# A transformer layer on eight cores: value weights in four pieces under four token tiles, key weights by head, roots on GpSimd, reordered loads, and an earlier entry to the down projection

### What does this kernel compute?

```python
h = layernorm(x)
q, k, v = h @ wq.T, h @ wk.T, h @ wv.T        # 16 query heads, 4 key/value heads of 128
mask = (j <= i) & ((j < 4) | (j >= i - 255))  # sink of 4 tokens, window of 256
p = exp(s - max(s)) * mask;  a = p / maximum(sum(p), 1e-9)
x = x + (a @ v) @ wo.T
g = layernorm(x)
x = x + ((silu(g @ gate.T * gs) * (g @ up.T * us)) @ down.T) * ds   # 5632 wide, ternary weights
```

### What was edited?

Four token tiles are loaded first and transposed before the value products are finished; their value products run in four quarters of the contraction, in four PSUM banks, each quarter behind its own quarter of the value weights. Key weights come in four loads, one per head, and key products stand one or two heads at a time between the token tiles. The root and reciprocal of both layer norms are `pow` on GpSimd instead of a ScalarE square root and a VectorE reciprocal. The sum of the softmax is bounded from below by an own VectorE instruction ahead of the reciprocal. Loads of query and down weights are issued in another order. The first gate products wait for the banks that they write one by one, and the down projection starts without the last pair's hidden products, which it waits for in the last step of its first phase.

```diff
+    def keys_at(i):
+        if i in (4, 5):
+            return ((0, i - 4),)
+        if i in (6, 7):
+            return ((0, i - 4), (1, i - 6))
+        if i in (8, 9):
+            return ((1, i - 6),)
+        if 10 <= i < 18:
+            return (((i - 2) // 4, (i - 2) % 4),)
+        return tuple((4, hc) for hc in range(4)) if i == 18 else ()
+    def v_bank(i):
+        return 4 + i if i in (2, 3) else 2 + i % 2
     # TensorE, first stage
-        for i in range(5):
-            a_transposes(i)
-            a_values(i)
-        a_transposes(5)
-        for i in range(6, NBT + 1):
+        for i in range(2):
+            a_transposes(i)
+        pe.wait_ge(m_wv[0], 16)
+        for i in range(2):
+            a_values(i, range(4))
+        for i in range(2, 4):
+            a_transposes(i)
+        for i in range(2, 4):
+            a_values(i, range(4))
+        for part in range(1, 4):
+            pe.wait_ge(m_wv[part], 16)
+            for i in range(4):
+                a_values(i, range(4 * part, 4 * part + 4))
+        a_transposes(4)
+        for i in range(5, NBT + 1):
             if i < NBT:
                 a_transposes(i)
             a_values(i - 1)
-            if i == 7:
-                a_keys(0)
-            if (i - 3) % 4 == 0:
-                a_keys((i - 3) // 4)
+            for G, hc in keys_at(i - 1):
+                a_keys(G, hc)
     # TensorE, first gate quartet
-            if q == 0 and sp == 0:
-                pe.wait_ge(v_x1, 64)
+            if Q == 0:
+                pe.wait_ge(v_x1, 61)
             ...
             gu_phase(Y, xS2[sp], T2, True)
+            if Q == 0:
+                pe.wait_ge(v_x1, 62)
             ...
+            if Q == 0:
+                pe.wait_ge(v_x1, 64)
             gu_phase(Z, xS1[sp], T1, True)
     # TensorE, down projection
+                if n == 0 and g == 10 and G % 2 == 0:
+                    pe.wait_ge(v_h, 4 * (NPAIR * (G // 2 + 1) - 1) + 1)
             ...
-                    pe.wait_ge(v_h, 4 * NPAIR * (sp + 1))
+                    pe.wait_ge(v_sum5, 5 * (NQ * (sp + 1) - 1))
+                    pe.wait_ge(a_si, 4 * NPAIR * (sp + 1) - 3)
+                    pe.wait_ge(v_h, 4 * (NPAIR * (sp + 1) - 1))
     # VectorE
-            dve.wait_ge(a_sd, i + 1)
-            dve.reciprocal(rs, sd).then_inc(v_rs1, 1)
-            dve.wait_ge(v_rs1, i + 1)
+            dve.wait_ge(p_r1, i + 1)
             ...
             dve.wait_ge(a_exp, 2 * (p + 1))
+            dve.tensor_scalar_max(st_sum[i], st_sum[i], 1e-9).then_inc(v_sm, 1)
+            dve.wait_ge(v_sm, p + 1)
             dve.reciprocal(st_rec[i], st_sum[i]).then_inc(v_pn, 1)
     # SyncE, token loads
-            if 2 <= i <= 3:
-                sp_.wait_ge(m_wv[i - 2], 16)
+            if i == 4:
+                sp_.wait_ge(m_wv[2], 16)
+            if i == 5:
+                sp_.wait_ge(m_wv[3], 16)
     # GpSimd
-        for i in range(2):
-            pool.dma_start(out=wvt_sb[:, 8 * i:8 * i + 8, :], in_=dwvt[:, 8 * i:8 * i + 8, :],
+        for i in range(4):
+            if i < 2:
+                pool.wait_ge(m_y[(1, 3)[i]], 16)
+            pool.dma_start(out=wvt_sb[:, 4 * i:4 * i + 4, :], in_=dwvt[:, 4 * i:4 * i + 4, :],
                            max_dma_last_dim=8192).then_inc(m_wv[i], 16)
+        def ln1_rsqrt(i):
+            ...
+            pool.tensor_add(ve, var, cst_sb[0:rw, 1:2]).then_inc(p_v1, 1)
+            pool.wait_ge(p_v1, i + 1)
+            pool.tensor_tensor(rs, ve, cst_sb[0:rw, 3:4], ALU.pow).then_inc(p_r1, 1)
             ...
+        for i in range(NBT):
+            if 5 <= i < 9:
+                pool.wait_ge(m_y[i % 4], 16 * (i // 4 + 1))
+                pool.dma_start(out=wkt_sb[:, i - 5], in_=dwkt[i - 5], max_dma_last_dim=8192
+                               ).then_inc(m_wk[i - 5], 16)
+            ln1_rsqrt(i)
+            if i == 12:
+                pool.dma_start(out=idb, in_=dide).then_inc(m_mask, 16)
+                for head in range(4):
+                    wq_load(head)
     # GpSimd, order of the query (wq) and down (d) loads in attention
-        4 5 d0 d1 6 d2 7 d3 d4 8 d5 d6 9 d7 d8 10 d9 11 d10 d11 12 14 13 d12 15 d13 d14 d15
+        4 5 d0 d1 d2 6 d3 7 d4 d5 8 d6 9 d7 d8 13 10 d9 d10 11 d11 12 14 d12 d13 15 d14 d15
     # GpSimd, second layer norm: the roots of all 16 tiles, the last six among the first weight loads
-        for t in range(T_POW):
+        for t in range(10):
             o_rsqrt(t)
             ...
+                if sp == 0 and q < 2:
+                    for t in ((10, 11, 12), (13, 14))[q]:
+                        o_rsqrt(t)
+                if sp == 0 and q == 2:
+                    o_rsqrt(15)
                 if sp == 0:
                     for u in range(D_ATT, 44):
-                        if d_quartet(u) == q:
+                        if d_quartet(u) == q - 1:
                             d_load(u)
```

More of the change, by code:

```diff
@@ L231, in build_nc @@
     m_const, m_gu = sem("m_const"), sem("m_gu")
-    m_wk, m_wv = sem("m_wk"), [sem(f"m_wv{i}") for i in range(2)]
+    m_wk, m_wv = [sem(f"m_wk{h}") for h in range(4)], [sem(f"m_wv{i}") for i in range(4)]
     m_idh = sem("m_idh")
@@ L249, in build_nc @@
     m_out = [sem(f"m_out{i}") for i in range(4)]
-    v_st, v_sg, a_sd, v_rs1, v_nb1, v_norm = (
-        sem("v_st"), sem("v_sg"), sem("a_sd"), sem("v_rs1"), sem("v_nb1"), sem("v_norm"))
+    v_st, v_sg, p_v1, p_r1, v_nb1, v_norm = (
+        sem("v_st"), sem("v_sg"), sem("p_v1"), sem("p_r1"), sem("v_nb1"), sem("v_norm"))
     a_norm = sem("a_norm")
@@ L265, in build_nc @@
     t_o, v_x1, v_bn, v_ag = sem("t_o"), sem("v_x1"), sem("v_bn"), sem("v_ag")
-    a_sd2, v_rs, v_nb, a_xn = sem("a_sd2"), sem("v_rs"), sem("v_nb"), sem("a_xn")
+    v_nb, a_xn = sem("v_nb"), sem("a_xn")
     v_us, v_xs, t_xt, a_xt = sem("v_us"), sem("v_xs"), sem("t_xt"), sem("a_xt")
-    a_dg = sem("a_dg")
+    a_dg, v_sm = sem("a_dg"), sem("v_sm")
     v_t, t_ph, a_sn, v_sum5 = sem("v_t"), sem("t_ph"), sem("a_sn"), sem("v_sum5")
@@ L292, in a_rows @@
         return SINK if b == LAST else 128
+    def keys_at(i):
[8 more added lines that the diff above has]
+        return tuple((4, hc) for hc in range(4)) if i == 18 else ()
+    K_ORDER = [k for i in range(NBT) for k in keys_at(i)]
+    def v_bank(i):
+        return 4 + i if i in (2, 3) else 2 + i % 2
     def a_dest(b):
@@ L316, in wq_slot @@
     def wq_slot(head):
-        return head % 4 if head < 4 or head > 11 else head % 2
+        return head if head < 4 else head % 2 if head < 12 else (0, 2, 3, 1)[head - 12]
     def wq_uses(head):
@@ L403, in build_nc @@
     T_FIRST = 3
-    T_POW = 3
     def store(eng, e):
@@ L461, in a_transposes, with a_values @@
                 k.then_inc(t_tr, 1)
-        def a_values(i):
+        def a_values(i, part=range(DC)):
             b = TILES[i]
             rw = a_rows(b)
-            pe.wait_ge(a_tr, 2 * (i + 1))
-            if i >= 2:
-                pe.wait_ge(a_v, i - 1)
-            for dc in range(DC):
[L470 to L487, removed]
@@ L490, in _ @@
-        for i in range(5):
-            a_transposes(i)
-            a_values(i)
-        a_transposes(5)
-        for i in range(6, NBT + 1):
+            if part[0] == 0:
+                pe.wait_ge(a_tr, 2 * (i + 1))
+                if i >= 4:
+                    pe.wait_ge(a_v, i - 1)
+            for dc in part:
+                k = pe.matmul(ph(v_bank(i))[0:rw, :], lhsT=a_dest(b)[:, dc, :],
+                              rhs=wvt_sb[:, dc, :], start=(dc == 0), stop=(dc == DC - 1))
+            if part[-1] == DC - 1:
+                k.then_inc(t_v, 1)
@@ new lines, in a_keys @@
+        def a_keys(G, hc):
+            x, ng = (xgh, HALO + SINK) if G == 0 else (xg[G - 1], 512)
+            n = K_ORDER.index((G, hc))
+            if G == 0:
+                pe.wait_ge(m_wk[hc], 16)
+            if n >= 2:
+                pe.wait_ge(a_k, n - 1)
+            for dc in range(DC):
+                k = pe.matmul(ph(4 + n % 2)[:, 0:ng], lhsT=wkt_sb[:, hc, dc, :],
+                              rhs=x[:, dc, :], start=(dc == 0), stop=(dc == DC - 1))
+            k.then_inc(t_k, 1)
@@ L866, in o_scale @@
             mean, var, sd, rs, nb = (bag[t % 2][:, i:i + 1] for i in range(5))
[L867 to L872, removed]
+            dve.wait_ge(p_rs, t + 1)
             dve.tensor_scalar(nb, mean, rs, -1.0, ALU.mult, ALU.mult).then_inc(v_nb, 1)
@@ L1101, in _ @@
     def _(act):
[L1102 to L1106, removed]
         def ln1_apply(i):
@@ L1128, in v_copy, with k_copy @@
             act.copy(vs[0:rw] if b == LAST else vt[0:rw, :, b, :],
[L1129 to L1147, removed]
+                     ph(v_bank(i))[0:rw, :].rearrange("p (k h) -> p k h", k=NKV)).then_inc(a_v, 1)
+        def k_copy(G, hc):
+            n = K_ORDER.index((G, hc))
+            act.wait_ge(t_k, n + 1)
+            if G == 0:
+                sinks = ph(4 + n % 2)[:, HALO:HALO + SINK].unsqueeze(1)
```

(65 more changed lines are left out.)

### Where does the old version spend its time?

The page is one execution under the profiler, slowest core; times in us unless marked ns, Lnnn a source line. Parts: engine busy times, 40 slices in busy tenths (PEclk is TensorE's granted clock), DMA queues, the critical chain, the costliest instruction groups (busy, mean ns, idle before and its releaser), DMA issues.

```text
span 2421.4 us, 36280 instructions; the slowest of 8 cores (2407.4 to 2421.4 us)
## 1 busy us (share of the span) xinstructions
PE 2354.4 (97%) x11904; PEld 1110.7 (46%) x11904; DVE 1262.7 (52%) x2362; ACT 799.5 (33%) x1683; POOL 168.0 (7%) x244
## 2 busy tenths in 40 slices
PE   4999999899999999999999999999999999999998
PEld 2544555455444444444444444444444444444443
DVE  4432667678434676666765512166666666661212
ACT  3453778788332323232323000013333333310000
POOL 0000000000000000010100011020000000000101
PEclk9999999999999999999999999999999999999999
DMA  9630556594445799989964469885444444446885
GB/s 201 154 72 6 95 130 131 121 198 122 166 156 184 160 184 169 179 162 182 175 134 105 127 173 224 224 173 97 87 87 88 87 87 88 87 126 170 198 232 101
DMA packets 151411, 341.59 MB, mean 141 GB/s; under 512 B 18232, under 2 KB 57784, under 8 KB 147136
## 3 DMA queue, kind: packets, MB, share of 16 engines
q0 software_dynamic: 46192, 155.67, 38.8%
q1 hardware_dynamic: 102928, 179.42, 24.2%
q10 hardware_dynamic: 2112, 4.19, 0.5%
HBM read 396.32 MB, written 78.12 MB: 196 GB/s over the span
## 4 chain that ended last, share of the span: by engine, by line
PE 86%; DMA 8%; DVE 2%; issue 2%; ACT 1%; POOL 0%; DVEq 0%; SPq 0%; POOLq 0%; ACTq 0%
PE pb L632 35%; PE pb L706 21%; PE pb L529 9%; PE pb L513 9%; DMA dnsums<-dsum 4%; DMA wraw<-gt 3%; PE pb L485 3%; PE pb L472 3%; PE pb L551 2%; PE pb L565 1%; DMA wvt_sb<-wvt 1%; PE pb L718 1%; PE pb L457 1%; PE pb L584 1%; PE pb L587 1%
## 5 line engine op out<-in xcount | busy, mean ns | idle before, releaser
L632 PE MATMUL pb<-xh,wraw 128*128 128x512 f16 x2816 | 636.7, 379 | 0.0
L632 PE MATMUL pb<-xh,wsum 128*128 128x512 f16 x2112 | 485.0, 379 | 6.0 <-ACT ev L1284 4.8
L632 PEld LDWEIGHTS pb<-xh,wraw 128*128 128x128 f16 x2816 | 275.5, 98 | 332.0
L632 PEld LDWEIGHTS pb<-xh,wsum 128*128 128x128 f16 x2112 | 206.1, 98 | 256.8 <-issue 9.4
L706 PE MATMUL pb<-dring,h 128*128 128x512 f16 x1408 | 309.2, 382 | 4.0 <-DVE h L980 4.0
L513 PE MATMUL pb<-xg,wqb 128*128 128x512 f16 x1024 | 240.8, 383 | 1.7 <-ACT qao L1170 1.6
L529 PE MATMUL pb<-wot,qao 128*128 128x512 f16 x1024 | 227.6, 379 | 0.8 <-ACT qao L1208 0.8
L706 PEld LDWEIGHTS pb<-dring,h 128*128 128x128 f16 x1408 | 138.5, 98 | 173.1 <-issue 9.6
L706 PE MATMUL pb<-dring,hs 128*128 128x512 f16 x968 | 210.7, 379 | 0.0
L1284 ACT COPY ev<-pb 128x512 f32<-128x512 f32 x88 | 51.5, 586 | 417.9 <-PE pb L632 306.5
L529 PEld LDWEIGHTS pb<-wot,qao 128*128 128x128 f16 x1024 | 98.4, 98 | 112.7 <-issue 1.3
(11 more groups left out here) (132 smaller groups left out, 2464.8 us busy)
## 6 DMA issues: line engine op xcount, KB each, us to landing
dring<-dnsums SPq DMA_DIRECT2D x297, 256.0 KB, 4.1
wraw<-gt POOLq DMA_DIRECT2D x44, 1024.0 KB, 9.1
wraw<-ut POOLq DMA_DIRECT2D x44, 1024.0 KB, 8.5
draw<-dnt POOLq DMA_DIRECT2D x44, 512.0 KB, 7.2
dnsums<-dsum SPq DMA_DIRECT2D x44, 512.0 KB, 6.1
dnsums<-draw SPq DMA_DIRECT2D x44, 384.0 KB, 5.2
xb<-xo SPq DMA_DIRECT2D x32, 512.0 KB, 7.6
x1t<-xo SPq DMA_DIRECT2D x16, 1024.0 KB, 7.2
```

Of the source, the lines that this page charges most:

```text
L632: i = pe.matmul(ph(bank), lhsT=w[:, c, :], rhs=x[:, :, c, :], start=(first and c == 0), stop=(c == 7), skip_group_check=True)
```

### How fast was the old version?

| | |
|---|---|
| time, median of 3 | 2419.79 us (2418.59 to 2440.73) |
| profiled execution | 2422.99 us, span of its slowest core 2421.4 us |
| TensorE busy | 2354.4 us, 97% |
| VectorE, ScalarE, GpSimd busy | 1262.7, 799.5, 168.0 us |
| chain that ended last | TensorE 86%, DMA 8%, VectorE 2%, issue 2%, ScalarE 1% |

### Faster or slower?

The kernel now needs 1.0% less time.

The changed kernel takes 2407.1 us (2404.76 to 2410.76, 11 runs). Its ratio to the kernel before is 0.9896, 95% interval 0.9866 to 0.9926. The forecast was 2406 us. In most later executions of the kernel before the time was 2435 to 2447 us; in those whose cores are on record, pairs of cores had a mean granted clock of 0.980 to 0.985 over the span, against 0.992 or more on the others. Executions of over 2480 us, in which a whole die had a lowered clock (2499.2 us and more of the kernel before, 2484.22 us with the old load order, 2868.64 and 2879.15 us of the last kernel of the experiments), are left out of the comparisons and of the medians of the experiments. The profiled execution of before has no core at 0.81, so the two profiles can be compared core by core.

The account below looks back on a forecast made before the run. TensorE was taken to bound the kernel (97% of the span matmul), so gains come only from its 67 us idle. 9 + 4 + 4 - 3 = 14 us turns 2419.8 into about 2406 us, range 2394 to 2418.

Parts of the forecast that it names:

- the start: First 60 us, 32 us of TensorE lost: four tiles transposed and partly multiplied while weights land save 9 us, 4 to 13.
- Attention: Two TensorE waits for the softmax diagonal, 10.0 us in all: the moved loads were to take away 4 us.
- the new maximum: New VectorE maximum ahead of the reciprocal in each of 128 attention steps: mostly hidden, charged at 3 us.
- The two down projections: Start of both down projections: two waits for the last hidden product, 4.0 us together, were all to go.
- transfers then limit: At the start: four tiles and value weights need about 33 us of transfers; last quarter of the products ends near 38 us.
- strongest case against the change: Attention: maximum and its wait lengthen each of 128 steps by 0.2 us unhidden, 26 us against 14 + 3 gained: about 2429 us.

Follow-up runs that it names:

- the last kernel of the experiments: The changed kernel with the first layer norm's roots back on ScalarE and VectorE, new order of tiles, products and loads kept: 2400.66 us.

### Why the total was right and the start was wrong

**The total.** 2406 us was forecast and 2407.1 us measured, but that is luck, as errors cancelled. The start was to save 9 us and lost 2.4. Attention, with the new maximum, was to save 4 - 3 = 1 us, and its stretch shrank by 10.2. The two down projections were to save 4 us, and the stretches that hold their entries shrank by 5.7.

**The main cause** of the gain over an execution of the kernel before with no lowered clock (12.7 us in the time, 13.6 us in the mean span) is the order of the weight loads in attention. With the old order put back alone the kernel took 2417.24 us, 10.1 us more; with the new order alone in the kernel before, the stretch from the first query to the first gate product fell from 613.2 to 601.8 us. The wait that went was not TensorE's own: a down-weight load stood on GpSimd behind a query-weight load that had waited 22.56 us for its buffer, VectorE stood 7.72 us at that weight sum, and the softmax diagonal, for which TensorE waited 6.64 us, stood behind it.

**A second cause makes the measured gain larger.** The ratio is 0.9896, past the 1% within which the prediction had put a chance of 0.78, while 2407.1 us is 0.9948 of 2419.79 us. The kernel before often runs with pairs of cores at a mean granted clock of 0.980 to 0.985 and then takes 2435 to 2447 us. In the kernel before with the new load order alone, the trace shows what such a core does: it stands at 0.81 from 38 to about 197 us and reaches its first query product 24 us later. The changed kernel did so in none of its 11 runs (mean granted clock 0.995 or more on every core). The prediction did not have this at all: the profile it read came from an execution without it. The new tile order with the old roots, and roots on GpSimd with the old tile order, were each built alone, and neither showed the lowered clock on a pair of cores in the three and four executions compared.

**The start: the step that failed.** The prediction said that with four tiles ahead "transfers then limit", and put the end of the four tiles' value products near 38 us. It came at 58.1 us, as the chain of work that ended last shows (start us, us, what):

```profile
6.72 17.01 DMA xb<-xo
...
24.26 0.86 POOL wvt_sb L1457 x2
...
46.75 11.38 PE pb L487 x52
```

The prediction counted bytes and left out that GpSimd now both issued the loads and took the roots, in one order. Tile 0's root waited from 9.4 to 25.85 us behind a load that itself waited for tile 3. The Trainium skill, page "PSUM — Partial Sum Buffer", section "Engine vs sequencer instructions", says that the queues of ScalarE, VectorE and GpSimd are strictly first in, first out; the trace agrees, with 16.4 us between a finished variance and its root. With three roots moved ahead of that wait the products ended at 44.8 us, the first query product came 11.6 us earlier, 9.3 us before that of the kernel before, and the kernel took 2394.37 us. So the 9 us could be had; the program order took them. Of the 20 us between 38 and 58.1 us the order on GpSimd explains 13.3. The other 6.8 us are TensorE's own work, which a count of bytes leaves out: with the roots moved ahead, 56 of the four tiles' 64 value products still stand behind the transposes of the fourth tile, and that kernel's chain has them in one piece (L487 is the line of the value products):

```profile
31.61 13.17 PE pb L487 x56
```

**The down projection: mechanism right, size low.** The last hidden products were needed only in the last step of the first phase, and two waits of 2.0 us were to go, 4 us; both went. With the old entry put back alone the stretches grew by 6.3 us. Most of the rest is clock: after the idle stretch the granted clock stood at 0.66 over five us on one core, and it fell behind eight of the sixteen entries on the eight cores, where the stretches were 1.3 to 2.6 us longer than without the wait.

**Attention: the wait right, its cause half right, size low.** The prediction took 4 of the 10.0 us of waits for the diagonal, unsure whether the collision would move. It did not move: 0.0 to 0.8 us were left. It had VectorE stand behind a store of weight sums; that holds for the smaller wait (4.8 us of VectorE, 3.4 of TensorE), while the larger was for a load of down weights (7.72 and 6.64 us). Of the 10.2 us by which the stretch shrank, 1.2 us is only the earlier start of the first gate product. The fourth phase behind it lost 1.4 us of that again to ScalarE, whose wait grew from 1.4 to 2.8 us, and on seven cores the granted clock then fell as well.

**The maximum.** 3 us were charged for a VectorE maximum in each of 128 steps. With the new load order alone, without the maximum, the stretch was 601.8 us; the changed kernel took 603.0 us and starts its first gate product 1.2 us earlier. So 2.4 us are left for the maximum, the second norm's roots on GpSimd and all else that differs there. With the old load order the same reckoning leaves 0.2 us (612.2 us in the changed kernel, 613.2 before). Either is a net of costs and savings, and the stretch also moved by 2.9 us when the first norm's roots alone were changed (610.3 us), so the price of the maximum by itself is not shown. The prediction's strongest case against the change had the maximum cost 26 us; nothing near that is seen.

### What carries over to other kernels?

When work is moved to an engine that also issues loads, read its program from the top: an operation stands behind every wait ahead of it, and here 0.8 us of work for one root was held back for 16.4 us. A load whose data an in-order engine will sum belongs ahead of loads that must wait for a buffer. Moving a wait is not removing it: the first gate product starts 1.2 us earlier, and a later phase waits 1.4 us longer. And a total that comes out right is to be split by stages before it is believed: here +2.4 and -10.2 us had hidden behind one good number.

### What did the runs show of the hardware?

In one execution of the kernel before with the new load order, the granted clock of three pairs of cores (0 and 1, 2 and 3, 4 and 5) went to 0.81 at 38 us, in the middle of a stage with matmuls and gaps, and came back to 1.00 near 197 us while matmuls went on without a gap. Cores 6 and 7, with the same program in the same execution, stood at 1.00 over the same windows (38 to 39 and 160 to 180 us). The two levels of the clock are 1.2 and 2.4 GHz; 0.81 held over 20 us of full work is neither. The Trainium skill, page "TensorE: Matmul & The Clock Gate", section "Seeing it yourself", tells of a peak-current limit that takes a whole die to 13/16 of full clock and holds it while the load lasts. The size agrees with 0.81; the reach and the end do not, since cores 4 and 5 had it without their die's cores 6 and 7, and it ended under load. Another execution, of the changed kernel with the old roots, does agree in reach: it took 2868.64 us, the mean granted clock of cores 0 to 3 was 0.818 to 0.824 over the whole span, and that of cores 4 to 7 was 0.995. What sets off the lowered clock of the pairs is open.

A short idle stretch can bring the lower level. Behind a single wait of 2.76 us in the first gate quartet the granted clock of core 4 was 0.51 over 3.5 us, in which 9 matmuls ran instead of 18; in the kernel before there were two waits at this place, of 1.16 and 1.41 us, and all eight cores stood at 1.00 from 790 to 820 us. It does not always come: core 1 had the same wait of 2.76 us and stayed at 1.00.
